# Stacked half tiles, a ring of two for VectorE's products, and one more split pair, in an exact-product interaction network on one core

**Profiler page.** The page is one execution under the profiler, slowest core; times in us unless marked ns, Lnnn a source line. Parts: engine busy times, 40 slices in busy tenths (PEclk is TensorE's granted clock), DMA queues, the critical chain, the costliest instruction groups (busy, mean ns, idle before and its releaser), DMA issues.

```text
span 2473.3 us, 32883 instructions
## 1 busy us (share of the span) xinstructions
PE 2387.6 (97%) x8972; PEld 1625.0 (66%) x8972; DVE 2266.7 (92%) x2004; ACT 1460.1 (59%) x1738; POOL 2138.0 (86%) x1379
## 2 busy tenths in 40 slices
PE   0899999999999999999999999999999999999999
PEld 0566666666666666666666666666666666666666
DVE  1799999999999989999998999999999999999996
ACT  1456565565656556565665656656565665656664
POOL 6789898889898888999888988898899889988864
PEclk9999999999999999999999999999999999999999
DMA  3856665675756756765665756756765666856751
GB/s 89 290 181 220 228 221 192 192 230 182 260 193 202 230 173 212 239 206 186 211 226 180 251 182 201 240 178 223 236 197 191 211 224 190 264 172 200 241 177 38
DMA packets 277470, 504.67 MB, mean 204 GB/s; under 512 B 24736, under 2 KB 35504, under 8 KB 277184
## 3 DMA queue, kind: packets, MB, share of 16 engines
q1 hardware_dynamic: 256960, 499.02, 61.5%
q0 software_dynamic: 20480, 5.28, 1.9%
HBM read 478.66 MB, written 25.57 MB: 204 GB/s over the span
## 4 chain that ended last, share of the span: by engine, by line
PE 89%; POOL 6%; issue 3%; DMA 1%; DVE 1%; ACT 0%; POOLq 0%; SPq 0%; ACTq 0%
PE acc L829 85%; POOL emb L466 3%; POOL loP L476 3%; PE misc L869 1%; PE misc L877 1%; PE misc L870 1%; PE misc L838 1%; PE misc L884 0%; DMA rot<-x_scratch 0%; DVE zP L744 0%; DMA x_scratch<-x0T 0%; ACT hiD L590 0%; DVE zD L748 0%; DVE loD L756 0%; DMA emb<-in_tbl,ids_sb 0%
## 5 line engine op out<-in xcount | busy, mean ns | idle before, releaser
L476 POOL TENSOR_TENSOR loP<-zP,hiP 128x1024 fp32r<-128x1024 f32 (+1 forms) x576 | 1375.5, 2399 | 132.6 <-PE acc L829 95.3
L829 PE MATMUL acc<-zF,wF 128*128 128x512 f32 (+2 forms) x1920 | 902.6, 595 | 0.0
L585 ACT ACTIVATE hiP<-zP 128x1024 fp32r<-128x1024 f32 (+1 forms) x576 | 609.5, 1058 | 347.7 <-DVE zP L744 236.0
L590 ACT ACTIVATE hiD<-zD 128x1024 fp32r<-128x1024 f32 x448 | 460.0, 1027 | 535.0 <-DVE zD L748 319.2
L466 POOL DMA_INDIRECT emb<-in_tbl,ids_sb x640 | 608.8, 951 | 177.5 <-issue 148.7
L756 DVE TENSOR_TENSOR loD<-zD,hiD 128x1024 fp32r<-128x1024 f32 x448 | 547.8, 1223 | 74.7 <-ACT hiD L590 68.9
L829 PEld LDWEIGHTS acc<-zF,wF 128*128 128x128 f32 (+2 forms) x1920 | 361.6, 190 | 285.3 <-issue 247.8
L829 PE MATMUL acc<-hiP,wL 128*128 128x512 f32 (+1 forms) x1152 | 529.7, 460 | 3.5 <-ACT hiP L585 3.5
L829 PE MATMUL acc<-hiP,wH 128*128 128x512 f32 (+1 forms) x1152 | 453.9, 394 | 0.0
L829 PE MATMUL acc<-loP,wH 128*128 128x512 f32 (+1 forms) x1152 | 407.3, 435 | 13.0 <-POOL loP L476 12.7
L829 PE MATMUL acc<-hiD,wL 128*128 128x512 f32 x896 | 405.0, 452 | 4.4 <-ACT hiD L590 4.4
(11 more groups left out here) (73 smaller groups left out, 2141.7 us busy)
## 6 DMA issues: line engine op xcount, KB each, us to landing
bcB<-x_scratch SPq DMA_DIRECT2D x192, 1024.0 KB, 5.4
bcA<-x_scratch SPq DMA_DIRECT2D x128, 1024.0 KB
rot<-x_scratch SPq DMA_DIRECT2D x64, 1792.0 KB
x_scratch<-x0T SPq DMA_DIRECT2D x64, 390.0 KB
rep<-x_scratch SPq DMA_DIRECT2D x192, 78.0 KB
emb<-in_tbl,ids_sb POOLq DMA_INDIRECT x640, 2.4
bcA<-in_w_rows SPq DMA_DIRECT2D x2, 1280.0 KB, 9.0
wt<-in_W_top SPq DMA_DIRECT2D x2, 512.0 KB, 11.1
```

What stands on the lines that cost most here:

```text
L476: nc.gpsimd.tensor_tensor(loP[:rows, n % RPL, :, :], zP[:rows, n % RPZ, :, :], hiP[:rows, n % RPH, :, :].bitcast(F32), ALU.subtract).then_ ...
L585: nc.scalar.activation(hiP[:rows, n % RPH, :, :], zP[:rows, n % RPZ, :, :], ACT.Copy).then_inc(s_hiP, 1)
L590: nc.scalar.activation(hiD[:rows, n % RDH, :, :], zD[:rows, :, :], ACT.Copy).then_inc(s_hiD, 1)
L829: mm = nc.tensor.matmul(acc[:, layer, :], w, x, start=begin and t == 0, stop=end and t == len(terms) - 1)
```

**Starting point.**

| | before |
|---|---|
| time, median of 3 (lowest to highest) | 2472.29 us (2472.19 to 2473.71) |
| profiled execution: its time, its span | 2475.11 us, 2473.3 us |
| TensorE busy (PE) | 2387.6 us (97%) |
| VectorE busy (DVE) | 2266.7 us (92%) |
| ScalarE busy (ACT) | 1460.1 us (59%) |
| GpSimd busy (POOL) | 2138.0 us (86%) |
| first and last start of a product zP of segment 0 (two in each of 64 steps) | 69.1 and 2403.6 us |
| granted TensorE clock, share of full | 0.996 |

**Computes.**

```python
# B = 2048, fields h and k = 39, d = 16; w0 (39,39,128), w1 and w2 (39,64,128) over k = 64 rows of xk
e = stack([tbl_f[ids[:, f]] for f in range(39)], axis=1)
x0 = xk = e
for idx, (W, b) in enumerate([(w0, b0), (w1, b1), (w2, b2)]):
    z = relu(einsum('bhd,bkd,hks->bsd', x0, xk, W) + b[None, :, None])
    if idx != 2:
        xk = z[:, :64, :]
        direct.append(z[:, 64:, :])
    else:
        direct.append(z)
z = sum(concatenate(direct, axis=1), axis=-1)
h = concatenate([z, dense_ctx], axis=1)
h = maximum(h @ W_top1 + b_top1, 0)
h = maximum(h @ W_top2 + b_top2, 0)
y = h @ W_top3
```

**Change tried.**

- Layer 1's last pair turns from F to D: a step has 8 D pairs, 9 P pairs and 6.5 F pairs, where it had 7, 9 and 7.5.
- The half tile of a layer holds the same 64 product rows twice, and its weights stand twice too. Where the pair is split, the low part of the lower 64 partitions is written over the high part there, so that one operand holds high rows above and low rows below, and two matmuls (wL and wH) replace three. The two subtractions of that pair are of 512 columns each. Where the pair is F, the matmul reads 64 rows. The last load of bcB becomes two DMAs.
- zD moves from PSUM to SBUF with two buffers; loP gets a third buffer; the scratch of the dynamic DMAs is set to 8192.
- VECTOR, TENSOR, SCALAR_AT, POOL_AT and two entries of SLOTS have new orders.

```diff
--- before.py
+++ after.py
@@ -35,38 +35,38 @@
 
 VECTOR = {
     "0": "PFPF",
-    "H": "DPlDPlDFFl",
-    "1": "PDPFlFDPlDPFl",
+    "H": "DPDlPFDlFl",
+    "1": "PDPFDlPDlPFDll",
     "T": "PDFl",
 }
 
 
 TENSOR = (
-    "0h0 top1 top2 0h1 0h3 dense 0l0 Hh0 Hh1 Hh2 Hl0 0h2 0l2 Hl2 Hh3 Hh4 Hh5 Hl1 top3 half0 Hl4 Hh6 "
-    "1h1 1h3 1h0 Hl3 1h4 1h2 1l0 1l1 1h6 1h5 half1 1l5 1l2 1h9 1h7 1l6 1l7 1h8 1l8 Th2 Th0 Tl0 Th1 "
-    "Tl1"
+    "top1 0h0 0h1 dense 0h3 top2 0h2 Hh0 0l0 Hl0 Hh1 Hh2 0l2 Hh4 Hh5 Hh3 top3 Hl2 Hl5 Hl1 half0 Hh6 "
+    "Hl3 1h0 1h1 1h3 1l1 1h2 1h4 1l0 1l4 1h6 1h5 1h8 1l2 1l6 1l5 1h9 1h7 1l9 half1 1l7 Th0 Th2 Th1 "
+    "Tl0 Tl1"
 ).split()
 
 
 SCALAR_AT = {
-    "top2": ("H", 3),
+    "maps1": ("0", 1),
+    "maps2": ("H", 1),
+    "maps0": ("H", 5),
+    "half0": ("1", 3),
+    "rep": ("T", 0),
+    "half1": ("T", 2),
+    "top2": ("H", 2),
     "top3": ("1", 4),
-    "embD": ("1", 0),
+    "dense": ("H", 1),
     "top1": ("1", 5),
-    "maps2": ("H", 2),
-    "maps0": ("H", 5),
-    "maps1": ("0", 1),
-    "rep": ("T", 0),
-    "half0": ("1", 2),
-    "half1": ("1", 7),
-    "dense": ("H", 2),
+    "embD": ("H", 5),
 }
 POOL_AT = {
-    "finish2": ("H", 1),
+    "finish2": ("T", 0),
     "add01": ("H", 0),
-    "add2": ("H", 1),
+    "add2": ("H", 2),
 }
-RF, RPZ, RPH, RPL, RDH, RDL = 2, 3, 3, 2, 2, 2
+RF, RPZ, RPH, RPL, RDZ, RDH, RDL = 2, 3, 3, 3, 2, 2, 2
 COPIES = 5
 EARLY_FIELDS = 32
 AHEAD_FIELDS = 10
@@ -79,7 +79,7 @@
 
 SLOTS = [
     2, 1, 0, 2, 1, 0, 0, 0, 3,
-    2, 0, 1, 2, 4, 1, 0, 0, 2,
+    2, 0, 1, 2, 4, 0, 0, 0, 3,
     2, 0, 0, 0, 4, 0, 0, 2, 0,
     1, 2, 1, 1, 0, 2, 0, 0, 3,
 ]
@@ -101,6 +101,11 @@
     return 1 if seg == "0" and pos == 3 else 2
 
 
+def stacked(seg, pos):
+
+    return LAYER[seg] > 0 and slot_of(seg, pos) == TILES // 2 - 1
+
+
 def slot_of(seg, pos):
 
     return ORDER2[pos + (len(PAIRS["H"]) if seg == "T" else 0)] if LAYER[seg] == 2 else pos
@@ -129,6 +134,7 @@
         zP = sb("zP", [P, RPZ, 2, CHUNK])
         hiP = sb("hiP", [P, RPH, 2, CHUNK], F32R)
         loP = sb("loP", [P, RPL, 2, CHUNK], F32R)
+        zD = sb("zD", [P, RDZ, 2, CHUNK])
         hiD = sb("hiD", [P, RDH, 2, CHUNK], F32R)
         loD = sb("loD", [P, RDL, 2, CHUNK], F32R)
 
@@ -163,7 +169,6 @@
         acc = ps("acc", [P, 3, CHUNK])
         xk1 = ps("rep_or_xk1", [P, CHUNK])
         xk2 = ps("xk2", [P, CHUNK])
-        zD = ps("zD", [P, 2, CHUNK])
         misc = ps("misc", [P, CHUNK])
 
 
@@ -362,9 +367,14 @@
                                  ).then_inc(s_bcA[k % 2], 16)
 
             def load_bcB(b, k, q):
-                sp.dma_start(bcB[:, GROUP * q:GROUP * (q + 1), :],
-                             x0_rows(5 * (q + 2), b * BCOLS + k * CHUNK,
-                                     [[PITCH, P], [11 * PITCH, GROUP], [1, CHUNK]])).then_inc(s_bcB[q], 16)
+                row, col = 5 * (q + 2), b * BCOLS + k * CHUNK
+                tiles = GROUP if q < GROUPS_B - 1 else GROUP - 1
+                sp.dma_start(bcB[:, GROUP * q:GROUP * q + tiles, :],
+                             x0_rows(row, col, [[PITCH, P], [11 * PITCH, tiles], [1, CHUNK]])).then_inc(s_bcB[q], 16)
+                if tiles < GROUP:
+                    sp.dma_start(bcB[:, GROUP * q + tiles, :],
+                                 x0_rows(row + 11 * tiles, col, [[0, 2], [PITCH, HALF], [1, CHUNK]])
+                                 ).then_inc(s_bcB[q], 16)
 
             def write_chunk(b, g, odd):
 
@@ -473,6 +483,12 @@
                 rows = P if LAYER[seg] else ROWS0
                 pool.wait_ge(s_hiP, st.count("P", n + 1))
                 wait_count(pool, s_usedP, st.count("P", n + 1 - RPL))
+                if stacked(seg, PAIRS[seg].index(("P", i))):
+                    nc.gpsimd.tensor_tensor(loP[:, n % RPL, 0, :], zP[:, n % RPZ, 0, :],
+                                            hiP[:, n % RPH, 0, :].bitcast(F32), ALU.subtract)
+                    nc.gpsimd.tensor_tensor(hiP[HALF:, n % RPH, 1, :], zP[HALF:, n % RPZ, 1, :],
+                                            hiP[HALF:, n % RPH, 1, :].bitcast(F32), ALU.subtract).then_inc(s_loP, 1)
+                    return
                 nc.gpsimd.tensor_tensor(loP[:rows, n % RPL, :, :], zP[:rows, n % RPZ, :, :],
                                         hiP[:rows, n % RPH, :, :].bitcast(F32), ALU.subtract).then_inc(s_loP, 1)
 
@@ -587,7 +603,7 @@
                 else:
                     act.wait_ge(s_mulD, st.count("D", n + 1))
                     wait_count(act, s_usedD, st.count("D", n + 1 - RDH))
-                    nc.scalar.activation(hiD[:rows, n % RDH, :, :], zD[:rows, :, :], ACT.Copy).then_inc(s_hiD, 1)
+                    nc.scalar.activation(hiD[:rows, n % RDH, :, :], zD[:rows, n % RDZ, :, :], ACT.Copy).then_inc(s_hiD, 1)
 
             def maps(st, layer, b, k):
 
@@ -744,8 +760,8 @@
                     nc.vector.tensor_tensor(zP[:rows, n % RPZ, 0:tiles, :], x0, xk, ALU.mult).then_inc(s_mulP, 1)
                 else:
 
-                    wait_count(dve, s_loD, st.count("D", n))
-                    nc.vector.tensor_tensor(zD[:rows, 0:tiles, :], x0, xk, ALU.mult).then_inc(s_mulD, 1)
+                    wait_count(dve, s_loD, st.count("D", n + 1 - RDZ))
+                    nc.vector.tensor_tensor(zD[:rows, n % RDZ, 0:tiles, :], x0, xk, ALU.mult).then_inc(s_mulD, 1)
 
             def low(st, seg, i):
 
@@ -753,7 +769,13 @@
                 dve.wait_ge(s_hiD, st.count("D", n + 1))
                 wait_count(dve, s_usedD, st.count("D", n + 1 - RDL))
                 rows = P if LAYER[seg] else ROWS0
-                nc.vector.tensor_tensor(loD[:rows, n % RDL, :, :], zD[:rows, :, :],
+                if stacked(seg, PAIRS[seg].index(("D", i))):
+                    nc.vector.tensor_tensor(loD[:, n % RDL, 0, :], zD[:, n % RDZ, 0, :],
+                                            hiD[:, n % RDH, 0, :].bitcast(F32), ALU.subtract)
+                    nc.vector.tensor_tensor(hiD[HALF:, n % RDH, 1, :], zD[HALF:, n % RDZ, 1, :],
+                                            hiD[HALF:, n % RDH, 1, :].bitcast(F32), ALU.subtract).then_inc(s_loD, 1)
+                    return
+                nc.vector.tensor_tensor(loD[:rows, n % RDL, :, :], zD[:rows, n % RDZ, :, :],
                                         hiD[:rows, n % RDH, :, :].bitcast(F32),
                                         ALU.subtract).then_inc(s_loD, 1)
 
@@ -775,7 +797,8 @@
                         lows += 1
                         continue
                     if seg == "1" and pos >= DOUBLE and pos % 2 == 0:
-                        dve.wait_ge(s_bcB[(pos - DOUBLE) // 2], 16 * c + 16)
+                        q = (pos - DOUBLE) // 2
+                        dve.wait_ge(s_bcB[q], (16 if q < GROUPS_B - 1 else 32) * (c + 1))
                     multiply(st, seg, pos)
                     pos += 1
 
@@ -823,8 +846,14 @@
                 if kind != "F":
                     weights = [wL, wH] if part == "h" else [wH]
                 pe.wait_ge(ready, st.count(kind, n + 1))
+                halves = kind != "F" and stacked(seg, pos)
                 terms = [(x[:rows, weight(seg, pos, j)[1], :], z[:, j, :])
-                         for j in range(tiles_of(seg, pos)) for x in weights]
+                         for j in range(1 if halves else tiles_of(seg, pos)) for x in weights]
+                if kind == "F" and stacked(seg, pos):
+                    terms[1] = (wF[:HALF, weight(seg, pos, 1)[1], :], z[:HALF, 1, :])
+                if halves and part == "l":
+                    both = (hiP if kind == "P" else hiD)[:, n % (RPH if kind == "P" else RDH), 1, :]
+                    terms += [(x[:, weight(seg, pos, 1)[1], :], both) for x in (wL, wH)]
                 for t, (w, x) in enumerate(terms):
                     mm = nc.tensor.matmul(acc[:, layer, :], w, x, start=begin and t == 0,
                                           stop=end and t == len(terms) - 1)
@@ -962,7 +991,7 @@
     for layer in (1, 2):
         w = np.asarray(inputs[f"L0_rec_w{layer}"])
         tiles = w[(p[:, None] + offset[None, :]) % FIELDS, (p % HALF)[:, None]]
-        tiles[HALF:, TILES - 1] = 0.0
+        tiles[HALF:, TILES - 1] = tiles[:HALF, TILES - 1]
         out[f"w{layer}_rows"] = tiles
     w = np.asarray(inputs["L0_rec_w0"])
     rows, columns = (np.zeros((P, TILES0, P), np.float32) for _ in range(2))
@@ -982,7 +1011,7 @@
     import concourse.bacc as bacc
     from concourse.bass_utils import run_bass_kernel_spmd
 
-    nc = bacc.Bacc("TRN2", target_bir_lowering=False, num_devices=1)
+    nc = bacc.Bacc("TRN2", target_bir_lowering=False, num_devices=1, dynamic_dma_scratch_size=8192)
     arrays, ins = {}, {}
 
     columns = np.concatenate([np.asarray(inputs[name]).reshape(-1, P).T for name in _COLUMNS], axis=1)
```

**Forecast.** TensorE's order was taken as the bound: 0.58 us less a step, 37 us over 64 steps, gives 2472.3 - 37 = about 2435 us; with 6 us left for TensorE's stalls, 2441 us, range 2431 to 2462.

**After the run.** Slower: a run takes 26.5% more time than it did.

The changed kernel takes 3128.14 us (median of 4, 3126.82 to 3129.05) against 2472.95 us for the kernel before in the same comparison (2472.19 to 2473.71). The ratio is 1.265, with a 95% interval of 1.263 to 1.267: 655 us slower, where a gain of 31 us was forecast.

A forecast was written before the change was run, and what follows sets the result against it.

The forecast's parts named there:

- A full operation takes a place of 1.13 us: VectorE's timeline: each full operation priced at 1.13 us, one of 512 columns at 0.60 us.
- the move of zD to SBUF as a second buffer: VectorE's products: a ring of two lets it multiply ahead, with subtractions one or two operations behind; no size given.
- VectorE's work in a step as 35.7 us: VectorE, per step: 30 full and one short operation, 34.5 us; the stacked subtraction adds two short ones, giving 35.7 us.
- TensorE's 36.48: TensorE's new step in us, after 0.58 us less than the 37.06 us before.
- The rival that it named: VectorE becomes the bound: 38.3 us a step, about 2550 us, or 37.6 us, about 2507 us; slower given 0.07.
- 0.58 us of TensorE's step: Layer 1's last pair: split and stacked, five matmuls cost 1.14 us against about 1.72 us plain; 37 us over 64 steps.
- where 1.20 was reckoned: VectorE's stacked subtraction: two short operations of 0.60 us each, raising its step from 34.5 to 35.7 us.
- VectorE's slack: VectorE against TensorE's step: slack falls from 2.6 to 0.8 us a step.
- 6 us for stalls of TensorE: Allowance for TensorE's stalls, left because most of VectorE's waits were expected to shrink: 6 us.
- TensorE set the pace before: Steady running: TensorE busy for all of a 148 us stretch, its order setting 64 steps of 37.06 us.
- the prices of its matmuls: TensorE: matmuls on split products start 0.23 us apart; a plain pair of four matmul records costs about 1.72 us.
- most of VectorE's waits for ScalarE's high parts would shrink: VectorE's waits for hiD, 68.9 us before or 1.1 us a step: most expected to shrink.

**Why the prediction was wrong.**

**The main cause.** 2441 us were forecast, and the changed kernel took 3128.14. Moving VectorE's product zD from PSUM to SBUF gave VectorE's subtraction zD - hiD two operands in SBUF, and such an instruction and a subtraction or addition of GpSimd's do not run at the same time: one waits until the other has ended. The 384 long subtractions went from 1223 to 2650 ns. In the changed kernel, letting them read their first operand from a constant in PSUM (so that what they compute is left out) took the time from 3128 to 2547 us, 581 of the 655 us. In the kernel before, moving zD to SBUF and nothing else took it from 2474 to 2925 us. With GpSimd's own subtractions cut to 4 of 512 columns, the changed kernel, zD in SBUF, took 2494 us and its subtractions 1245 ns. The sum of the rows fits: with zD in SBUF the subtractions take (2650 - 1216) x 384 + (1546 - 687) x 128 + (1034 - 694) x 128 ns = 704 us more than from PSUM, of which part fell on time in which VectorE would have been idle (it was idle for 202 us with the PSUM operand and for 88 us without).

The Trainium skill states this rule in "SBUF — State Buffer", section "Who interferes with whom": a VectorE instruction with two SBUF inputs contends with a GpSimd instruction that reads SBUF, and an exclusive lock holds back the later one until the first is done. The trace agrees in both directions: VectorE's subtraction ended 1.09 us after GpSimd's, and GpSimd's addition of 0.74 us took 1.64 us behind VectorE's. Where two of GpSimd's came in a row, the wait went on through the second: 5.67 us. The record of starts does not always tell which of the two comes second: 17 of VectorE's subtractions that began beside a gather, up to 0.26 us before GpSimd's next subtraction or addition, still waited for it.

**The step that failed: the price of VectorE's subtraction, "A full operation takes a place of 1.13 us".** That price came from rows in which each VectorE instruction of the steady part had one operand in PSUM: the products read xk there, the subtractions read zD there. The prediction counted the move of zD to SBUF as a second buffer and nothing else, and took VectorE's work in a step as 35.7 us, less than TensorE's 36.48. With the subtractions at a mean of 2.65 us the step went to (3051.4 - 69.1) / 63 = 47.3 us, and VectorE was busy for 97% of the run. The rival that it named (VectorE nearly full, its gaps kept, 2507 to 2550 us) has no place for an instruction that grows, and it lies 578 us below the result.

**Of the stacking, half was missed.** The prediction saved 0.58 us of TensorE's step by stacking the half tile of layer 1's last pair, and took layer 2's half tile for a plain one. The new order puts a D product at its place, so two pairs in a step are stacked; the low matmuls of D products number 896 = 14 a step, which is 8 pairs less one matmul for each of two. By the prices of the trace before, TensorE's saving is 0.58 + 0.23 = 0.81 us a step, 52 us in all, and not 37. But VectorE pays for two: each stacked pair's two subtractions hold 1.42 us, where 1.20 was reckoned. VectorE's step is then 23 x 1.13 + 0.60 + 6 x 1.13 + 2 x 1.42 = 36.2 us, as much as TensorE's 36.25, and not 35.7.

**The balance was too tight.** The prediction let VectorE's slack fall from 2.6 to 0.8 us a step and left 6 us for stalls of TensorE; both were too kind. Without the wait of VectorE and GpSimd for each other the changed kernel took 2547 us, still 3.0% above the kernel before (2.8 to 3.2%). Of these 73 us, 56 went when GpSimd no longer waited for the sample indices (2491 us). In the block looked at, that load landed 9.25 us after its issue, GpSimd stood 5.0 us, and TensorE behind it 2.5 us and then worked 6.8 us at the lower level of its clock. Another 57 us went when VectorE's stacked subtractions were cut to 64 columns (2434 us). The saving of TensorE is real, then, and shows only when both are out of the way, in a kernel that leaves out part of the work. Why the indices take a median of 8.7 us to land in the 2547 us run, where they took 4.8 us in the kernel before (and GpSimd waited at most 1.4 us for them), stays open: it was not tried, nor were the third loP buffer, the scratch of the dynamic DMAs and the orders one by one.

**What was right.** TensorE set the pace before, and the prices of its matmuls held: the step of 36.45 us in the fastest run, the one of 2434 us, is 0.2 us from the 36.25 us that they give. (The step measured, like the 37.06 us before, counts from the first zP product of the first step to the second of the last one, which makes it 0.04 us too long.) That most of VectorE's waits for ScalarE's high parts would shrink held too: 68.9 us before, 19.2 us in the run of 2547 us. With one buffer in PSUM again, and the subtractions in the earlier places that this asks for, the kernel took 2634 us against 2547; which of the two made the difference was not shown.

**What to carry to other kernels.**

Before an operand of VectorE moves from PSUM to SBUF, look at where its other operand lies and at what GpSimd does meanwhile: if both are then in SBUF and GpSimd is busy with subtractions or additions of its own, the price of the instruction from the old trace no longer holds. A duration that grows in one group alone, while other groups of the same engine and shape keep theirs, and that ends a fixed time after another engine's instruction, is a wait inside the instruction; the engine's busy time holds it, and a table of waits does not show it. When one engine is relieved by loading another to the same level, small stalls such as a late index load stop being free.

**What the runs showed of the hardware.**

- The wait hides in the record of the instruction: VectorE looked 97% busy in the changed kernel, and the view of waits gave its 1024-column subtractions no wait at all, at a mean of 2650 ns.
- GpSimd's instructions in a row keep VectorE out through all of them: a subtraction that came as a pair of GpSimd's (4.64 us) began took 5.67 us, and the longest 9.31 us.
- The one that waits can be GpSimd: 33 of its subtractions that began 0.06 to 0.12 us after one of VectorE's, with GpSimd idle until then, took 3.33 to 3.37 us, where their mean was 2.40 us in the kernel before.
- Gathers are held too. The 334 that overlap one of VectorE's subtractions have a mean of 1.58 us, the other 306 of 0.95 us. They hardly hold VectorE back: the 92 subtractions of 1024 columns that began beside a gather have a median of 1.22 us. But 17 of them took 3.70 us or more: GpSimd's next subtraction or addition, which began up to 0.26 us after them, went first.
- TensorE's clock pays after its own waits: with the subtractions reading a constant in PSUM, behind a stall of 2.5 us its matmuls came 0.43 us apart instead of 0.23, at 1.2 instead of 2.4 GHz for 6.8 us.
